# Reordering one attention step: probability-value products between the scores, diagonal work split and moved

## The diff under test

In each step of the second pass, TensorE does the products of the step before after the first two scores and the first unit, where they came after all scores and units. Before step 116 the third and fourth score now stand before the halves of the second unit. The two halves of the diagonal work stand around the last score and the second half of the second unit; in a turn step the transposition stands in place of the first half, and both halves come at the end. ScalarE takes the diagonal exponential after the output copy and the layer-norm work of the step. VectorE does its multiplication by the decay table at the beginning of the even step, where it stood between the two units of the odd step before (in a turn step after the second one). The instructions are the same.

```diff
@@ TensorE, a1_pe
                 if T >= RING:
                     scores_pe(t, T, 2)
                     scores_pe(t, T, 3)
-                if turn is not None:
-                    maxima_pe(t, turn)
-                elif T - 1 not in TURNS:
-                    diag(HEADS[0:2])
-                    diag(HEADS[2:4])
-                unit(1, 0)
-                if T < RING:
-                    scores_pe(t, T, 2)
-                unit(1, 1)
-                if T < RING:
-                    scores_pe(t, T, 3)
                 if T == SIXTH_FREE:
                     t.wait_ge(ln_free, 1 + late_count(LN5[0], 1))
                 if T == PROJ_FROM:
...
                 if T > 0:
                     pv_pe(t, T - 1)
-                if T in TURNS or T - 1 in TURNS:
+                if T < RING:
+                    scores_pe(t, T, 2)
+                unit(1, 0)
+                if turn is None:
                     diag(HEADS[0:2])
-                    diag(HEADS[2:4])
+                else:
+                    maxima_pe(t, turn)
+                if T < RING:
+                    scores_pe(t, T, 3)
+                unit(1, 1)
+                if turn is not None:
+                    diag(HEADS[0:2])
+                diag(HEADS[2:4])
@@ ScalarE, a1_act
                 for i in range(GH):
                     exp_act(a, T, i)
-                if is_diag(T):
-                    diag_exp_act(a, T)
                 if T == LN5_AT:
                     square_act(a, LN5[0], 0, 6)
...
                 if s == 0 and n > 0:
                     half_out(a, n - 1, 1)
+                if is_diag(T):
+                    diag_exp_act(a, T)
@@ VectorE, a1_dve
-            fix_dve(v, 0)
             for T in range(NSTEP):
                 n, s = divmod(T, NS)
                 u = LEAD + 2 * T
+                if is_diag(T):
+                    fix_dve(v, T)
                 if T in TURNS:
                     both_sides_dve(v, TURNS[T])
                 if u < NUNIT:
                     unit_dve(v, u)
                 if T in TURNS:
                     maxima_dve(v, TURNS[T])
-                elif not is_diag(T) and T + 1 < NSTEP:
-                    fix_dve(v, T + 1)
                 if u < NUNIT:
                     unit_dve(v, u + 1)
-                if T in TURNS:
-                    fix_dve(v, T + 1)
```

## What the kernel has to compute

```python
def _L1_attn_a_ref(x, W_q, W_k, W_v, W_o, W_down_kv, W_up_k, W_up_v):
    b, s, d = x.shape          # 2, 1024, 128; H = 16 heads of HD = 8
    q = x @ W_q
    k = x @ W_k
    v = x @ W_v
    latent_kv = (k + v) @ W_down_kv
    k_rec = (latent_kv @ W_up_k).reshape(b, s, H, HD).transpose(0, 2, 1, 3)
    v_rec = (latent_kv @ W_up_v).reshape(b, s, H, HD).transpose(0, 2, 1, 3)
    qh = q.reshape(b, s, H, HD).transpose(0, 2, 1, 3)
    scores = jnp.einsum('bhqd,bhkd->bhqk', qh, k_rec) / math.sqrt(d)
    t = jnp.arange(s, dtype=jnp.float32)
    decay = jnp.exp(-LAMBDA_DECAY * jnp.abs(t[:, None] - t[None, :]))
    scores = scores * decay[None, None, :, :]
    attn = jax.nn.softmax(scores, axis=-1)
    out = jnp.einsum('bhqk,bhkd->bhqd', attn, v_rec)
    out = out.transpose(0, 2, 1, 3).reshape(b, s, d)
    return out @ W_o
```

## The kernel as it stood

| | before |
| --- | --- |
| median of 3 runs | 1183.07 us (1180.76 to 1186.91) |
| the profiled execution: its own time, its span | 1186.91 us, 1185.1 us |
| busy over the span: PE, DVE, ACT, POOL | 1061.4, 769.0, 649.0, 185.7 us |
| mean granted TensorE clock | 0.957 |
| VectorE unit reductions (L926), 256 of them | 306.0 us busy, 1220 ns each |
| ScalarE exponentials of scores (L1039), 512 of them | 248.9 us busy, 544 ns each |
| TensorE probability-value products (L1030), 1280 of them | 139.0 us busy, 525 ns each |

### Its profile

The page is one execution under the profiler, slowest core; times in us unless marked ns, Lnnn a source line. Parts: engine busy times, 40 slices in busy tenths (PEclk is TensorE's granted clock), DMA queues, the critical chain, the costliest instruction groups (busy, mean ns, idle before and its releaser), DMA issues.

```text
span 1185.1 us, 14237 instructions
## 1 busy us (share of the span) xinstructions
PE 1061.4 (90%) x5214; PEld 398.6 (34%) x5224; DVE 769.0 (65%) x1234; ACT 649.0 (55%) x1098; POOL 185.7 (16%) x107
## 2 busy tenths in 40 slices
PE   5899998985999999999999999998899657999998
PEld 2233333331233333333333334443343212344343
DVE  2678236368899999999998221026499998973200
ACT  4687455262377777777777653335744474413321
POOL 0222810033000000000000000000164313460000
PEclk9899999996599999999999989999899978999999
DMA  7000000069633032130000000000000000000000
GB/s 256 1 2 1 0 0 1 12 237 288 119 55 57 7 60 42 21 61 4 7 8 3 7 1 0 1 0 1 0 1 1 1 0 1 0 1 1 18 1 18
DMA packets 31194, 38.24 MB, mean 32 GB/s; under 512 B 7964, under 2 KB 22300, under 8 KB 30744
## 3 DMA queue, kind: packets, MB, share of 16 engines
q1 hardware_dynamic: 31128, 37.37, 12.3%
HBM read 23.23 MB, written 13.86 MB: 31 GB/s over the span
## 4 chain that ended last, share of the span: by engine, by line
PE 60%; ACT 10%; DVE 10%; issue 3%; DMA 1%; SPq 1%; DVEq 0%; ACTq 0%; POOL 0%; another core or an unknown queue 0%
PE PS L1434 17%; PE PS L1030 11%; PE PS L1014 8%; ACT arena L1039 5%; DVE ffn L926 3%; PE PS L994 2%; PE PS L1423 2%; PE PS L1443 2%; PE PS L1424 2%; PE PS L916 2%; DVE arena L1657 2%; PE PS L981 1%; PE PS L1071 1%; PE PS L1599 1%; PE PS L1609 1%
## 5 line engine op out<-in xcount | busy, mean ns | idle before, releaser
L926 DVE CUSTOM_DVE_ANT_0 ffn<-PS,XP 128x1024 bf16<-128x1024 f32 x256 | 306.0, 1220 | 22.3 <-PE PS L916 20.4
L1039 ACT ACTIVATE arena<-PS 128x384 f32<-128x384 f32 (+1 forms) x512 | 248.9, 544 | 103.2 <-PE PS L1014 100.6
L916 PE MATMUL PS<-arena 48*128 48x512 bf16 (+3 forms) x704 | 170.5, 346 | 12.7 <-DMA arena<-scr 7.8
L1014 PE MATMUL PS<-arena 50*128 50x512 bf16 (+3 forms) x640 | 158.3, 325 | 10.8 <-ACT arena L1039 5.0
L1030 PE MATMUL PS<-arena 128*32 128x512 f32 (+1 forms) x1280 | 139.0, 525 | 0.0
L1462 ACT ACTIVATE arena<-PS,w_scl 128x512 f32<-128x512 f32 x64 | 43.7, 687 | 158.2 <-PE PS L1434 158.1
L1434 PE MATMUL PS<-arena,w_h1T 128*128 128x512 f32 x256 | 118.4, 609 | 11.5 <-DVE arena L1472 6.6
L1434 PE MATMUL PS<-arena,w_h2T 128*128 128x512 f32 x256 | 114.9, 594 | 0.0
L1014 PEld LDWEIGHTS PS<-arena 50*128 50x128 bf16 x640 | 43.0, 95 | 139.4 <-ACT arena L1039 117.9
L1657 DVE TENSOR_TENSOR_SCAN arena<-arena 128x512 f32<-128x512 f32 x64 | 83.1, 1298 | 0.1
L1686 POOL TENSOR_TENSOR arena<-arena 128x512 f32<-128x512 f32 x32 | 58.6, 1832 | 155.7 <-DVE arena L1665 155.7
(11 more groups left out here) (219 smaller groups left out, 1534.9 us busy)
## 6 DMA issues: line engine op xcount, KB each, us to landing
arena<-scr SPq DMA_DIRECT2D x64, 192.0 KB, 5.5
scr<-arena SPq DMA_DIRECT2D x16, 384.0 KB, 5.6
scr<-arena SPq DMA_DIRECT2D x16, 256.0 KB, 4.9
scr<-arena SPq DMA_DIRECT2D x16, 128.0 KB, 3.2
XP<-xT SPq DMA_DIRECT2D x1, 1024.0 KB, 5.0
w_h1T<-h1T SPq DMA_DIRECT2D x1, 1024.0 KB, 6.8
w_h2T<-h2T SPq DMA_DIRECT2D x1, 1024.0 KB, 8.4
arena<-MH SPq DMA_DIRECT2D x64, 4.0 KB, 1.7
```

The lines of the kernel that those rows point to most:

```text
L916: mm = t.matmul(PS[:, bank, k0 - lo:k1 - lo], packed(m, g, v, slice(q * P, (q + 1) * P), KP), packed(m, g, 2 + v, slice(k0, k1), KP), star ...
L926: v.tensor_tensor_reduce(JUNK[:, u % 2, :], PS[:, bank:bank + 2, :].rearrange("p a b -> p (a b)"), STRIP[:, at:at + S], 1.0, -3.0e38, ALU. ...
L1014: mm = t.matmul(PS[:, score_bank(T, i), at:at + b_ - a_], packed(n, g, 2 + v, slice(kt * P, (kt + 1) * P), KP + MROWS), packed(n, g, v, sl ...
L1039: nc.scalar.activation(PT[:, T % 2, score_head(T, i), a0_:a1_], PS[:, score_bank(T, i), a0_:a1_], ACT.Exp).then_inc(s_free, 1)
```

## Forecast, written ahead of the run

VectorE, busy 311.08 of 332 us in the 116 steps with maximum units, was taken as the bound. Half its 20.9 us idle time, about -9 to -10 us, with about 1 us either way at the end, gave 1174.5 us, range 1165 to 1183.

## On the chip

Slower: a run takes 0.79% more time than it did.

The changed kernel is slower: median 1194.77 us (1192.64 to 1195.42, five runs) against 1186.13 us (1180.76 to 1186.91, five runs) of the kernel before; ratio 1.0079, 95% interval 1.0064 to 1.0094. A gain of some 9 us was forecast, a loss of some 9 us was measured. The profiled execution of after took 1193.0 us, its span is 1191.2 us, 6.1 us more than before's. The traces show less of the loss than the medians do, as before's profiled execution, 1186.91 us, was the slowest of its five.

What follows compares the result with a forecast made beforehand.

Steps and rivals of the forecast that it cites:

- the ring: In the 116 steps with maximum units: first score, two exponentials (1.09 us), last score, products (0.99 us); 2.94 us.
- half of VectorE's 20.9 us of idle time: Steps with maximum units: VectorE busy 311.08 of 332 us; unit matmuls behind the products and the copy priced at half the idle time.
- The other two engines are not full: In the 116 steps with maximum units, only VectorE was taken as close to full; TensorE and ScalarE were not.
- The ring opens: Products placed behind the first two scores let the exponentials run under them, ending the 2.94 us loop of TensorE through ScalarE.
- way to the other side: Early products wait for the diagonal exponential every second step, 58 times about 0.3 us; VectorE starves; 1191 us; slower: 0.11.
- The copy of every eighth step: Output copy now runs ahead of the diagonal exponential, on which products wait; priced with the later unit matmuls at half the idle time.
- The turn: Split diagonal work ends ScalarE's waits, 14.9 us in 14 places; the diagonal exponential no longer stops TensorE after a turn.
- The sum: Whole kernel: about -9 to -10 us, with about 1 us either way in the last 12 steps.

## Review

### Why the prediction was wrong: the ring moved, it did not open

The prediction said that the steps went around a ring of TensorE and ScalarE, that products placed between the scores would hide the exponentials and open it, that the diagonal exponential would no longer stop TensorE after a turn (a step in which the maxima are transposed), and that half of VectorE's 20.9 us of idle time in the steps with units would then be won, 9 to 10 us. The kernel became 0.8% slower (1194.77 against 1186.13 us). The main cause: with the products early in the step, the next products wait for the third and fourth exponential of the step before, and after each even step for the diagonal exponential too; with that one instruction shortened by 0.32 us the changed kernel took 1172.58 us.

- **What bounded the kernel before.** That was right for one step in two. The odd step of 2.94 us is the first score, two exponentials of 1.09 us together, the last score and the products of 0.99 us, one behind the other. The even step of 2.62 us had no ring to open: its chain is TensorE's work alone. "The other two engines are not full" was wrong for TensorE, which was busy 309.69 of 332 us, as much as VectorE with 311.08. VectorE's idle time was the right limit for a gain, but VectorE was not what the steps waited for: its reductions have no part in the chain of 330 to 640 us.
- **"The ring opens": this step failed, and it is the main cause.** The products come out from behind the fourth score, but the third and fourth score come in behind the products, and the next products need the exponentials of these two. In the trace after, products at 457.20 us are followed by the third score, two exponentials of 1.09 us, the next step's second score and half a unit, and the next products at 460.09: 2.89 us, where the old ring had 2.94 us. The odd step won almost nothing. In the whole stretch of 330 to 640 us ScalarE's share of the chain rose from 20% to 36%, where it was to be hidden.
- **The diagonal exponential came into the ring.** In even steps it runs behind the fourth exponential, and the products now come early in the next step and wait for it: 54 waits, 15.9 us in all. The even step grew from 2.62 to 2.87 us. With this one instruction cut from 603 to 283 ns (one head of four, that part of the softmax left out) the changed kernel took 1172.58 instead of 1194.77 us; with the granted clock alike, 0.957 and 0.958 on average, the traces show 15.6 us of these 22 us. That is more than the whole loss. The prediction had this as its way to the other side, with 58 waits of 0.3 us and 1191 us, and gave it 0.11. That was the right account with too small a chance: the new ring was not added up.
- **The copy of every eighth step.** Named as a cost, rightly, and it is the largest one for a single pair: 5.70 to 6.22 us. The mechanism as put was wrong in part: the copy runs ahead of the diagonal exponential, but turning that order back gave 1194.72 us, no gain. In this kernel the products of the next half of the output must wait for the copy in any case, as it empties their bank; with the order turned back they waited 8.7 us for it in 13 steps, and the copy's pair still took 6.24 us. It is the early place of the products that exposes the copy.
- **The turn.** That ScalarE's 14.9 us of waits for the diagonal matmuls would go was right, and the pair with the turn fell from 7.08 to 6.31 us, but the pair behind it grew from 5.07 to 5.76 us. The diagonal matmuls at the end of the turn step now wait for VectorE's split of the maxima instead, 7.6 us in 14 turns. Together the two pairs around a turn went from 12.15 to 12.07 us only.
- **The sum.** Of a period of eight steps, -0.08 us around the turn, +0.19 in the plain pair, +0.52 in the one with the copy: +0.63 us, 8.5 us in 13 periods with one longer turn, less 1.7 us ahead of them and 0.6 behind them. But for rounding, that is the 6.1 us between the spans of the two traces. The medians lie 8.6 us apart, as the traced execution of the kernel before was the slowest of five. In the forecast's own sum, half of VectorE's 20.9 us is 10.5 us, where it has 9 to 10.

Neither half of the change is the culprit by itself. The kernel before with the products alone moved took 1245.77 us, and the changed kernel with the products alone put back 1228.72 us, of which a lower clock has a large part; each was run once. In these four kernels either place of the products was cheap only in one arrangement: early products with nothing between them and the third score, late products with nothing between the fourth score and them.

The Trainium skill, in Perfetto Trace Analysis, section Optimizing Scalar/DVE Operations, says that an engine that isn't saturated but causes bubbles on others may be helped by breaking up its instructions, so that work is done sooner. The trace agrees on the condition: ScalarE is busy 245.5 of 332 us, and TensorE's products stop 15.9 us for its diagonal exponential. What the runs show is the shorter instruction; broken up and done sooner it was not tried. The Trainium skill, in Perfetto Trace Analysis, section Identifying the Most-Contended Engine, has the engine of highest occupancy optimized first. Of VectorE and ScalarE that is VectorE in this stretch, 302.66 of 332 us in the changed kernel. The time came from one instruction of ScalarE instead, and VectorE's waits for units fell with it, from 26.6 to 16.9 us: here the occupancy alone did not name the instruction that paid.

Open is how near VectorE's 311 us of work the steps can come with the full softmax. With the short exponential a period still took 22.93 us. Open is also what the short exponential would win in the kernel before, whose odd and even steps do not wait for it outside the turns. The split of the diagonal work and VectorE's later decay multiplication were not undone one by one; the latter has no part in the chain of 330 to 640 us.

### What to carry to other kernels

When work is moved to break a ring, write down the new one before pricing it: start at the moved instruction, follow what it now delays, and go on until the same instruction of the next step. Add up that length, for each kind of step, and compare it with the old one; an instruction off the old path, as the diagonal exponential was, may be in the new. Idle time of the fullest engine is only the limit of a gain, and half of it is no estimate.

### What the runs showed that was not expected

- The granted clock differed with the order of the instructions. It was 0.99 to 1.00 in 316 to 648 us of the kernels before and after, but 0.87 in the kernel with the products put back. In its slow stretches the clock was at the lower of its two levels (1.2 of 2.4 GHz), and the products took 1.86 us instead of 0.99. TensorE had been busy 282.91 of 332 us there, the changed kernel 290.37 us. A slower order may thus cost twice, and its time is no clean measure of the order. It was one run of one kernel, and why the clock fell there is not shown.
- Taking 0.32 us from an instruction that occurs 63 times, 20 us in all, won 22 us by the medians and 15.6 us by the spans of the profiled executions (1191.2 to 1175.6 us). The two profiled executions had a mean granted clock of 0.958 and 0.957; the three executions that set the median had 0.964. With the median alone the instruction would have seemed to give back more than its own time.
